# Two stores and a queue drain taken out of block ends, a lookup moved ahead of the keys, and one variance chain for two

## The chip, the cores and the metric

The kernel runs on one core of a Trainium2 chip. The metric is the device time of one execution in microseconds (us). Three timed runs of the kernel before gave 2282.15, 2283.87 and 2286.86 us; the median is 2283.87 us.

## The reference

A graph of 2500 nodes with 256 features and 80000 edges, sorted by destination, goes through four stages, each added to its own input after a layer norm:

```python
edge_index = jnp.stack([src, dst])
x = x + _L0_gnn_ref(_layernorm(x), src, dst, ...)      # graph attention, 4 heads
x = x + _L0_ffn_ref(_layernorm(x)[None], ...)[0]       # 8 experts, 2 for each node
x = x + _L1_gnn_ref(_layernorm(x), edge_index, ...)    # graph transformer layer, 8 heads
x = x + _L1_ffn_ref(_layernorm(x)[None], ...)[0]       # 8 experts, the same 2 for all nodes
```

Both graph layers compute a score for every edge from a value of its source node and a value of its destination node, a softmax of the scores over the edges that end in one node, and the sum of the source nodes' feature rows weighed by it:

```python
scores = jax.nn.leaky_relu(e_s[edge_src] + e_d[edge_dst], NEG_SLOPE)
m = jax.ops.segment_max(scores, edge_dst, num_segments=N)
ex = jnp.exp(scores - m[edge_dst])
alpha = ex / jnp.maximum(denom[edge_dst], 1e-09)
agg = jax.ops.segment_sum(alpha[:, :, None] * h[edge_src], edge_dst, num_segments=N)
```

## The kernel before, in words

Nodes lie in 20 tiles of 128 (`NT`), edges in 625 tiles of 128. The program is a row of blocks. In a block each engine has its own instruction stream, and engines meet through semaphores alone. At the end of a block every engine meets the others at a barrier, and before it GpSimd (POOL) drains its queue of software DMAs. The blocks are:

1. `front` (barrier shown at line 256): norm, features and node scores of layer zero. It writes the table of feature rows and the 4 scores of each node as a destination (`dst_scores[0]`, line 314) to DRAM. SyncE's (SP's) last wait, line 315, is for all of these stores.
2. `edge_layer` of layer zero (line 3022), in three parts whose streams follow each other in one block: `edge_scores`, `edge_weights`, `pass_messages`.
3. `routed_experts` (line 1493): the first experts, then the features and node scores of layer one.
4. `edge_layer` of layer one, again line 3022, which starts with `clear_spent`: SP clears semaphores, and the other engines wait for it (line 136).
5. `transformer_dense` (line 2238) and `last_layer` (line 2572).

**Rows of an edge's source.** Every edge needs the feature row of its source. POOL fetches them with indirect DMAs, one for each tile of 128 edges. In an edge block POOL's stream is: gathers of quads of 8 tiles that are staged to DRAM for later (`gather_ahead`, line 936; SP writes them out at line 987), between the first four quads and the rest `place_scores`, then the gathers straight into the ring from which messages are made (`gather_quad`, line 894). Layer one stages its first three quads while the experts' block still runs.

**Scores.** An edge of the line of scores belongs to a node if it is the node's first edge. POOL scatters the destination's score to that place of the line with one indirect DMA for each tile of nodes (`place_score`, line 592), 20 in all for a layer, and then fetches the score with which each chunk of edges begins (`dst_start`, line 638) from `dst_scores`. The places are worked out once, in layer zero, by VectorE (DVE) in `place_first_edges`: 40 passes over 250 edges (line 582) and 4 short ones. Its result is waited for by `place_scores` of layer zero, line 624. In layer one, 8 of the 20 places are issued already at the end of the experts' block (`PLACED = 2`, times 4 tiles), once the scores of those nodes are there.

The source's score is looked up with matrix products: TensorE (PE) turns the node scores into `keys` (lines 774 to 785), DVE copies them out (line 738), DVE makes one-hot columns of the edges' ids (line 709), PE multiplies (line 769), and DVE takes the maximum (line 714). In layer zero `place_first_edges` stands between the first two one-hots and the first maximum.

**Waits of POOL in an edge block.** In `place_scores` every fourth place waits for `looked`, the number of lookups that PE has done (line 632); in layer one that is only the place of tile 16. The staged gathers after it wait for `looked` too (line 654), and for the store that frees their buffer. The gathers into the ring wait for the messages of an earlier quad (`summed`).

**Messages.** DVE multiplies a group of four tiles with its weights (line 1356) once SP has counted its rows as landed (lines 1270 to 1281), PE sums them into nodes (line 1375), and DVE adds the sums up (line 1351).

**Last layer.** DVE works out mean and variance from statistics that the block before left, in 7 linked instructions for tiles 0 to 7 and 7 more for tiles 8 to 19 (lines 2603 to 2609). ScalarE (ACT) takes a square root of each part (lines 2746 and 2748), and after the first one DVE takes the reciprocal (line 2616) and the shift (line 2617), after which ACT normalizes the early tiles (line 2751); the late tiles are DVE's (line 2622).

## Time and profile before

| | us |
|---|---|
| timed runs, median (range) | 2283.87 (2282.15 to 2286.86) |
| the profiled execution, its own time | 2272.28 |
| its span | 2270.3 |
| POOL busy | 1454.8 (64%) |
| DVE busy | 1639.3 (72%) |
| PE busy | 1578.6 (70%) |
| ACT busy | 835.9 (37%) |

Times in all views count from the start of the span. In the span the front ends at about 61, layer zero's edge block at 893, the experts' at 1181, layer one's edge block at 1998 and the dense block at 2117. The busy shares hide which engine is never free to start earlier: an indirect DMA is an instruction of 0.95 us on POOL, with 0.30 us before the next that count as idle. A name that ends in q (SPq, POOLq, DVEq) is an engine's sequencer, which issues, waits and drains.

### The profile page before, as it was taken

The numbers are of one execution on the slowest core, as the hardware profiler recorded it, in microseconds if no ns is written. First come the engines' busy times: TensorE is split into PE (matmuls) and PEld (weight loads), VectorE is DVE, ScalarE is ACT, GpSimd is POOL, SyncE is SP. The second block draws the span as 40 slices with busy tenths as digits, with TensorE's granted clock in tenths as the row PEclk, the third lists the DMA queues.
The fourth block names the chain that finished last, engine by engine and source line by source line (L and its number), as shares of the span: only waits on it lengthen the run. The fifth ranks groups of instructions, "written<-read, shape, count | busy, mean of one in ns | idle before, by whom it ended". The sixth has DMA issues, their size and how long they took to land. (4 is left out here: it accounts for less than half of the span.)

```text
span 2270.3 us, 38453 instructions
## 1 busy us (share of the span) xinstructions
PE 1578.6 (70%) x9905; PEld 1282.5 (56%) x9983; DVE 1639.3 (72%) x2677; ACT 835.9 (37%) x2138; POOL 1454.8 (64%) x1557
## 2 busy tenths in 40 slices
PE   4498135888756665588659999115688899769498
PEld 4477024666544444478647777114566676557387
DVE  7688834899755456677617888995588888696766
ACT  4365110000000001566313333125466777534554
POOL 4677777777777775618367777787777777700050
PEclk9699557999888777589779999657899999889799
DMA  5646644666433334345344666744566666330101
GB/s 165 222 127 222 203 150 140 205 219 198 141 106 106 107 107 140 116 145 175 123 137 138 203 199 224 243 158 129 185 222 199 222 213 209 107 106 1 47 10 37
DMA packets 132988, 346.47 MB, mean 153 GB/s; under 512 B 39881, under 2 KB 66521, under 8 KB 119347
## 3 DMA queue, kind: packets, MB, share of 16 engines
q0 software_dynamic: 66144, 180.94, 27.4%
q1 hardware_dynamic: 63407, 158.51, 19.8%
q10 hardware_dynamic: 3364, 6.16, 0.9%
q8 instruction: 31, 0.51, 0.1%
q14 instruction: 42, 0.34, 0.1%
HBM read 262.24 MB, written 83.28 MB: 152 GB/s over the span
## 5 line engine op out<-in xcount | busy, mean ns | idle before, releaser
L1356 DVE TENSOR_TENSOR ms_msg<-e_ring,ms_ps_w 128x1040 f32<-128x1040 f32 (+1 forms) x352 | 436.1, 1239 | 312.7 <-SPq L1281 307.9
L1375 PE MATMUL ms_ps_m<-ms_msg,ms_pick 128*128 128x260 f32 x1408 | 408.1, 447 | 196.9 <-DVE ms_msg L1356 112.9
L894 POOL DMA_INDIRECT e_ring<-table,e_index x465 | 440.2, 947 | 141.6 <-issue 137.9
L1375 PEld LDWEIGHTS ms_ps_m<-ms_msg,ms_pick 128*128 128x128 f32 x1408 | 304.0, 224 | 301.0 <-issue 247.2
L894 POOL DMA_INDIRECT e_ring<-table,l_index x369 | 359.5, 974 | 114.3 <-issue 111.4
L1375 PE MATMUL ms_ps_m<-ms_msg,all_xn 128*128 128x272 f32 x1408 | 362.2, 418 | 93.8 <-issue 75.4
L1375 PEld LDWEIGHTS ms_ps_m<-ms_msg,all_xn 128*128 128x128 f32 x1408 | 272.0, 200 | 183.9 <-issue 131.0
L936 POOL DMA_INDIRECT w_staged<-table,l_stage_index x256 | 262.7, 1026 | 89.6 <-issue 57.4
L769 PE MATMUL sc_ps_e<-sc_keys,sc_hot 125*128 125x100 bf16 (+1 forms) x3840 | 291.2, 230 | 20.9 <-DVE all_xn L714 17.1
L769 PEld LDWEIGHTS sc_ps_e<-sc_keys,sc_hot 125*128 125x128 bf16 x3840 | 255.9, 98 | 67.9 <-DVE all_xn L714 24.0
L671 ACT ACTIVATE sc_rows<-sc_ps_b 125x512 bf16<-125x512 f32 x320 | 173.2, 595 | 240.5 <-remote 110.3
L714 DVE TENSOR_REDUCE all_xn<-sc_ps_e 128x800 f32 (+1 forms) x240 | 235.9, 984 | 19.0 <-PE sc_ps_e L769 11.0
L1301 ACT ACTIVATE ms_ps_w<-all_xn 128x16 f32 x176 | 33.0, 187 | 562.8 <-DVE ms_msg L1356 562.2
L936 POOL DMA_INDIRECT e_ring<-table,e_stage_index x160 | 160.4, 1003 | 48.5 <-issue 42.8
L1351 DVE TENSOR_TENSOR all_acc<-all_acc,ms_ps_m 128x260 f32 (+1 forms) x352 | 148.4, 421 | 2.2 <-DVE all_acc L1351 1.3
L1342 DVE SCALAR_TENSOR_TENSOR ms_pick<-graph_dst_col,graph_tile_base,ms_ps_lane 128x512 f32<-128x512 f32 x176 | 130.2, 739 | 2.0 <-issue 1.5
L757 PE MATMUL sc_ps_b<-sc_pair,sc_which 128*128 (+1 forms) x242 | 82.3, 399 | 62.9 <-DMA sc_pair<-src_pair 45.0
L2738 POOL TENSOR_TENSOR all_xn<-all_xn,last_b 128x256 f32<-128x256 f32 x20 | 19.4, 1006 | 162.8 <-DVEq L2680 162.8
L1306 ACT ACTIVATE ms_gap<-graph_lane_row,ms_offset 128x128 f32<-128x128 f32 x352 | 119.8, 387 | 0.0
L709 DVE TENSOR_SCALAR sc_hot<-sc_rows,all_node_of 125x1024 bf16<-125x1024 bf16 x160 | 80.9, 507 | 33.5 <-PE sc_ps_e L769 29.1
L1314 ACT ACTIVATE all_xn<-ms_gap,ms_one 128x256 f32<-128x256 f32 x176 | 89.5, 508 | 0.0
L1342 DVE SCALAR_TENSOR_TENSOR all_xn<-graph_dst_col,graph_tile_base,ms_ps_lane 128x256 f32<-128x256 f32 x176 | 83.2, 473 | 0.3
(514 smaller groups left out, 2717.1 us busy)
## 6 DMA issues: line engine op xcount, KB each, us to landing
ahead<-w_staged SPq DMA_DIRECT2D x32, 1056.0 KB
e_ring<-ahead SPq DMA_DIRECT2D x32, 1056.0 KB
ahead<-e_ring SPq DMA_DIRECT2D x20, 1040.0 KB, 4.4
e_ring<-ahead SPq DMA_DIRECT2D x20, 1040.0 KB
e_ring<-table,e_index POOLq DMA_INDIRECT x465, 2.8
all_acc<-ahead SPq DMA_DIRECT2D x27, 256.0 KB, 3.4
ahead<-all_acc SPq DMA_DIRECT2D x27, 256.0 KB, 2.0
e_ring<-table,l_index POOLq DMA_INDIRECT x369, 2.8
```

The lines of the kernel that those rows point to most:

```text
L671: act.activation(rows[0:KEYS, q, half * HALF:(half + 1) * HALF], ps_b[(2 * q + half) % 4][0:KEYS, :], ACT.Copy).then_inc(rows_kept, 1)
L714: dve.tensor_reduce(edge[:, bass.ds(it * ITEM + sub * SL, SL), :], found, AX.X, ALU.max).then_inc(picked, 1)
L757: pe.matmul(ps_b[(2 * i + half) % 4][:, :], which[:, :], b[:, i, half * HALF:(half + 1) * HALF], start=True, stop=True).then_inc(spread, 1)
L769: mm = pe.matmul(ps_e[lane][:, t * SLOT:t * SLOT + C], hot[0:KEYS, q % HOTS, cols], keys[0:KEYS, part, :, :].rearrange("p g h -> p (g h)") ...
L894: pool.indirect_dma_start(out=g.ring[:, slot * QUAD + i // GT, i % GT, :], out_offset=None, in_=s.table[:, :], in_offset=bass.IndirectOffs ...
L936: pool.indirect_dma_start(out=stage.rows[:, b, t, :], out_offset=None, in_=s.table[:, :], in_offset=bass.IndirectOffsetOnAxis(ap=stage.ind ...
L1306: wide = act.activation(gap[:, t - OURS, :], s.lane_row[:, :], ACT.Abs, bias=offset[:, t:t + 1])
L1314: act.activation(pick[:, b, OURS:GT, :], gap[:, :, :], ACT.Relu, scale=-1.0, bias=one[:, 0:1]).then_inc(late_pick_ready, 1)
L1342: dve.scalar_tensor_tensor(out=pick[:, b, 0:OURS, :], in0=s.dst_col[:, bass.ds(group * GT, GT)][:, 0:OURS].unsqueeze(2).broadcast_to([P, O ...
L1351: dve.tensor_tensor(into, into, ps_m[(q - LATE) % DEPTH][:, 0:W], ALU.add).then_inc(added, 1)
L1356: dve.tensor_tensor(msg[:, b, :, 0:R].rearrange("p t (h o) -> p t h o", h=H), ring[:, bass.ds(slot, 1), :, :].rearrange("p a t (h o) -> p ...
L1375: mm = pe.matmul(ps_m[b][:, 0:W], pick[:, b, t, :], msg[:, b, t, :], start=t == 0, stop=t == GT - 1)
```

## The change

- The store of `dst_scores` counts on a semaphore of its own, `scores_out`, in both layers. The waits at the end of the front and of the experts' block no longer include it; POOL waits for it ahead of the `dst_start` gather.
- In layer zero, `place_first_edges` runs before DVE waits for the keys, and not after the first two one-hots.
- The experts' block ends without POOL's drain (`no_gpsimd_drain=True`), and 4 of the 20 places are issued in it, not 8 (`PLACED` 1 for 2).
- The last layer's variance is one chain over 20 tiles, followed by one square root and one reciprocal over 20 tiles.

```diff
@@ front, sync
-                sp.dma_start(node_view(s.dst_scores[0]), esed[:, :, H:2 * H]).then_inc(stored, 16)
-                sp.wait_ge(stored, 16 * (3 + NB))
+                sp.dma_start(node_view(s.dst_scores[0]), esed[:, :, H:2 * H]).then_inc(s.scores_out[0], 16)
+                sp.wait_ge(stored, 16 * (2 + NB))
@@ edge_scores, place_scores on gpsimd
+                pool.wait_ge(s.scores_out[1 if placed else 0], 16)
                 pool.indirect_dma_start(out=dst_start[:, :], out_offset=None, in_=node_dram[:, :],
@@ edge_scores, vector
             dve.memset(keys[:, 1:3, :, :], 0.0).then_inc(gap_set, 1)
+            if not placed:
+                place_first_edges(dve, Chain(dve, place_chain), s, near_flag, counted, place[:, :], present[:, :])
+                dve.sem_inc(first_edges, 1)
             dve.wait_ge(gap_set, 2)
             dve.wait_ge(moved, 1)
...
             for q in range(HOTS):
                 one_hot(q, q, True)
-            if not placed:
-                place_first_edges(dve, Chain(dve, place_chain), s, near_flag, counted, place[:, :], present[:, :])
-                dve.sem_inc(first_edges, 1)
@@ routed_experts
-    PLACED = 2
+    PLACED = 1
-        with nc.Block() as block:
+        with nc.Block(no_gpsimd_drain=True) as block:
...
-                sp.dma_start(node_view(s.dst_scores[1]), score[:, :, :]).then_inc(nodes_out, 16)
+                sp.dma_start(node_view(s.dst_scores[1]), score[:, :, :]).then_inc(s.scores_out[1], 16)
...
-                sp.wait_ge(nodes_out, 32)
+                sp.wait_ge(nodes_out, 16)
@@ last_layer, vector
-                for tiles in (early, late):
-                    variance(s.node_stats, tiles)
-                    dve.sem_inc(norm_var, 1)
+                variance(s.node_stats, slice(0, NT))
+                dve.sem_inc(norm_var, 1)
                 dve.wait_ge(norm_std, 1)
-                link(dve.reciprocal(rstd[:, early], std[:, early]))
+                link(dve.reciprocal(rstd[:, :], std[:, :]))
                 link(dve.scalar_tensor_tensor(out=shift[:, early], ...))
                 dve.sem_inc(shift_ready, 1)
-                dve.wait_ge(norm_std, 2)
-                link(dve.reciprocal(rstd[:, late], std[:, late]))
@@ last_layer, scalar
-                act.activation(std[:, early], var[:, early], ACT.Sqrt).then_inc(norm_std, 1)
-                act.wait_ge(norm_var, 2)
-                act.activation(std[:, late], var[:, late], ACT.Sqrt).then_inc(norm_std, 1)
+                act.activation(std[:, :], var[:, :], ACT.Sqrt).then_inc(norm_std, 1)
```

## Rows read from the trace of the kernel before

**Rows 1.** Waits of POOL, whole span: total us, times, longest us.

```profile
POOL e_ring L894 <- issue: 249.3, 815, 2.4
POOL w_staged L936 <- SPq L136: 10.7, 1, 10.7
```

**Rows 2.** Busy us (instructions) of each engine from 600 to 800 us.

```profile
600.00:800.00 200.00, 121.57 (x373) 92.44 (x373) 102.72 (x143) 8.81 (x47) 152.08 (x165) 0.79 0.39 107
```

**Rows 3.** Waits of DVE, whole span.

```profile
DVE ms_msg L1356 <- SPq L1281: 307.9, 92, 15.2
```

**Rows 4.** Timeline of POOL: ends of edge blocks (start, us, engine, line, [idle before]).

```profile
884.15 0.95 POOL L894 DMA_INDIRECT e_ring<-table,e_index  x1 [0.30 <-issue]
893.35 0.13 POOL L1497 IOTA moe_region<- 128x8 f32 x1 [8.26 <-POOLq L3022]
...
1989.97 0.94 POOL L894 DMA_INDIRECT e_ring<-table,l_index  x1 [0.30 <-issue]
```

**Rows 5.** Timeline of all engines around the end of the front.

```profile
52.44 0.36 SPq L313 DMA_DIRECT2D table<-front_h  x1
52.84 0.51 SPq L314 DMA_DIRECT2D dst_scores<-l_esed  x1
...
55.53 0.20 DVE L201 CAST l_parts<-front_rest 128x80 bf16<-128x80 f32 x1
61.59 2.86 SPq L698 DMA_DIRECT2D line<-l_low_fill  x5
...
62.64 2.13 POOL L936 DMA_INDIRECT e_ring<-table,e_stage_index  x1 [0.81 <-POOL e_stage_index L927]
```

**Rows 6.** Landing of the last store of line 313, then of line 314's.

```profile
DMA to landing us min/median/max: 3.2/3.2/3.2
...
DMA to landing us min/median/max: 8.3/8.3/8.3
```

**Rows 7.** Busy us of each engine, clock, DMA share, GB/s from 57 to 61 us.

```profile
57.00:61.00 4.00, 0.00 (x0) 0.00 (x0) 0.00 (x0) 0.00 (x0) 0.00 (x0) 0.50 0.00 0
```

**Rows 8.** Timelines of DVE and POOL around the end of the experts' block.

```profile
1165.10 0.24 DVE L201 CAST l_parts<-all_acc 128x160 bf16<-128x160 f32 x1
...
1164.66 0.96 POOL L592 DMA_INDIRECT line<-all_score,graph_first_edge  x1 [0.30 <-issue]
...
1169.76 0.97 POOL L592 DMA_INDIRECT line<-all_score,graph_first_edge  x1 [0.30 <-issue]
1181.44 2.39 POOL L936 DMA_INDIRECT w_staged<-table,l_stage_index  x1 [10.71 <-SPq L136]
```

**Rows 9.** Waits of POOL from 1197 to 1216 us.

```profile
POOL w_staged L936 <- PE sc_ps_e L769: 2.1, 1, 2.1
POOL line L592 <- PE sc_ps_e L769: 0.9, 1, 0.9
```

**Rows 10.** Layer zero: the keys, the passes of line 582, the first place.

```profile
75.77 0.47 DVE L738 CAST sc_keys<-sc_ps_e 100x300 bf16<-100x300 f32 x1 [11.34 <-PE sc_ps_e L784]
...
L582 DVE TENSOR_SCALAR_CACHE_REDUCE sc_near_flag<-all_acc,all_node_of x40: 464/468/471, 76.9 to 92.3; 128x250 bf16<-128x250 int32 x40
...
104.78 1.01 POOL L592 DMA_INDIRECT line<-l_esed,graph_first_edge  x1 [0.30 <-issue]
```

**Rows 11.** Timeline of DVE, then of ACT, at the start of the last layer.

```profile
2118.87 0.18 DVE L2603 TENSOR_TENSOR last_mean<-all_node_stats 128x12 f32<-128x12 f32 x1
...
2120.45 0.20 DVE L2616 RECIPROCAL last_rstd<-last_std 128x8 f32<-128x8 f32 x1
...
2118.81 0.21 ACT L2746 ACTIVATE last_std<-last_var 128x8 f32<-128x8 f32 x1 [10.04 <-DVEq L2614]
```

**Rows 12.** Timelines of POOL and DVE inside `edge_weights`, layer zero and one.

```profile
271.62 1.17 POOL L936 DMA_INDIRECT e_ring<-table,e_stage_index  x1 [0.30 <-issue]
...
1524.05 8.58 POOL L894 DMA_INDIRECT e_ring<-table,l_index  x1 [0.30 <-issue]
...
1528.79 3.01 DVE L1160 TENSOR_TENSOR all_acc<-all_acc,all_xn 128x640 f32<-128x640 f32 x4
```

More of the change, by code:

```diff
@@ L2874, in program @@
         s.filled = [ctx.enter_context(nc.semaphore(f"filled{layer}")) for layer in range(2)]
+        s.scores_out = [ctx.enter_context(nc.semaphore(f"scores_out{layer}")) for layer in range(2)]
         s.scattered = {tag: ctx.enter_context(nc.semaphore(f"scattered_{tag}")) for tag in ("sc0", "sc1")}
```

## The prediction

> **What bounds the kernel now.** The whole-span waits of POOL come first, because one row there is unlike the others: 815 gathers into the ring stood idle 249.3 us together, that is 0.306 us each, the same 0.30 us that every indirect DMA needs before it is issued [rows 1, 4]. So almost no gather waited for a free slot, for PE or for DVE. The windows say the same as a rate: from 600 to 800 us POOL is busy 152.08 us with 165 instructions, one in 1.21 us, while PE and DVE have 40% and 50% of the time free [rows 2]. The waits of DVE show the other side: 307.9 us of waiting for SP to report rows as landed [rows 3]. Both edge blocks, from 62.64 to 893 us and from 1181 to 1998 us, are therefore one string of POOL instructions with a period of 1.25 us. A block ends a fixed tail behind the last gather: that is issued at 884.15 in layer zero and at 1989.97 in layer one, and the next block begins near 893.3 and 1998 [rows 4]. What starts POOL's string later or puts an instruction into it costs its full length, and what only helps DVE or PE costs or gains nothing. The second thing to read is where the string starts: at the two block ends in rows 5 and 8.
>
> **The front's end.** The last table store is issued at 52.44 and lands after 3.2 us, at 55.64; the score store is issued at 52.84 and lands after 8.3 us, at 61.14; DVE's last copy ends at 55.73 [rows 5, 6]. SP's next DMA goes out at 61.59, 0.45 us after the landing, and POOL's first gather at 62.64, 1.50 us after it. Without the score store in the wait, DVE's end is the latest, so the block closes 61.14 - 55.73 = 5.4 us earlier; DVE also has to leave through its drain, for which I take 0.2 off: 5.2 us. The bounds are 4.4 us (a table store that lands a further 1 us late) and 5.4 us. The store stays in flight beside the next block. Behind it on SP's queue are the fills of the score lines, which POOL's places need; those are at 104.78 [rows 10], over 40 us later. The wait for it ahead of the `dst_start` gather, with all later staged gathers queued behind it, comes later still, so it is met and costs nothing. From 57 to 61 us no DMA engine moved anything [rows 7], so the store has no bandwidth to take from the gathers either.
>
> **`place_first_edges` ahead of the keys.** It moves 40 passes from 76.95 to 93.5 us (the passes of line 582 start between 76.9 and 92.3) to the place where DVE now idles 11.34 us for the keys [rows 10]. It takes about 16.7 us, so the keys leave DVE some 5.5 us later and the first maximum comes 16.7 - 5.5 = 11 us less a little, about 10 us, earlier. It issues no DMA. But who waits for it? POOL's first place stands at 104.78 behind 32 gathers, with 0.30 us before it: it did not wait for the places when they were ready at 93.6, and with the string 5.2 us earlier (99.6) it would not have either. The messages start earlier on DVE and then wait longer for rows. I take 0; the bounds are 0 and a gain of 10 us, the whole shift, if POOL were not the limit. Moving an engine off its idle time has no way to cost here, since the keys' 5.5 us are inside a lead of over 10 us.
>
> **The experts' end.** POOL issues the fourth place at 1164.66 (done 1165.62), the eighth at 1169.76 (done 1170.73), then does nothing for 10.71 us, until 1181.44; DVE ended at 1165.34 and waited too [rows 8]. With 4 places and no drain the last to arrive is POOL at 1165.62. From the close of the block to POOL's first gather I take the 1.50 us of the front (rows 5; the clearing of semaphores here may add 0.3): first gather at 1167.1, 14.3 us earlier than 1181.44. The four places that move across cost POOL 4 x (0.97 + 0.30) = 5.1 us in its string. That leaves 9.2 us. Then two waits go. In layer one the place of tile 16 had 0.9 us idle before it and the first staged gather after the places 2.1 [rows 9]; beyond the usual 0.30 that is 0.6 and 1.8 us of waiting for PE's lookups. Relative to the block's start POOL now arrives there 5.1 us later, and PE no later, so both are met: 2.4 us more. Sum: 9.2 + 2.4 = 11.6 us. The trace shows no barrier without the drain, so bounds: the least is that POOL needs its 10.71 us idle wherever the drain stands, and then only the waits go (places 5.1 us earlier, 5.1 us of places put back): 2.4 us. The most is 14.3 + 2.4 = 16.7 us, if the moved places fell into time in which POOL waits; the 815 gaps speak against that. I take 11.6, since the idle stretch starts when all work of POOL is issued and no DMA is due that the next block needs.
>
> **The last layer.** Seven instructions, of which the first starts at 2118.87, end before the reciprocal at 2120.45: 1.58 us for the second chain [rows 11]. It goes, but ACT's square root, which lay under it (0.21 us from 2118.81), is now waited for, with a hand-over of about 0.05 each way: 0.3 us. 1.58 - 0.3 = 1.3 us, as passes of 8 and of 12 columns both take 0.17 to 0.18 us and 20 columns will add a few hundredths. Bounds 1.0 and 1.5.
>
> **Sum.** 5.2 + 0 + 11.6 + 1.3 = 18.1 us. Against the profiled execution's own time: 2272.28 - 18.1 = 2254.2 us. The median of the timed runs is 2283.87, 11.6 us above that execution, and none of the parts is a matter of that difference; so I take the same 18.1 us off it: 2265.8 us.
>
> **Rivals.**
>
> *The starvation of POOL falls differently.* In `edge_weights` of layer one a single gather took 8.58 us, until DVE's 12 back-to-back passes of 0.81 us ended, 7.6 us more than the usual 0.95; beside the same 12 passes of layer zero the gathers took 1.17 us [rows 12]. There are three such series of passes in the kernel, one in layer zero and two in layer one, and one of them starved POOL. The change shifts POOL against DVE by 10 us in layer zero and by some 3 us in layer one, so the draw is made anew. One fewer: 2265.8 - 7.6 = 2258.2 us. One more: 2273.4 us. Two more: 2281.0 us. For a new draw speaks that it hangs on who comes first; against it, that most gathers slip between two passes at a cost of 0.22 us.
> The Trainium skill has a rule on it (SBUF — State Buffer, "SBUF: two separate sides"): VectorE and GpSimd share one port pair as an exclusive lock, and a DMA issued from GpSimd cannot have its descriptors written while VectorE holds it. By that rule the 8.58 us are the lock, and any shift can bring more of it; the row agrees for one series of three.
>
> *The drain comes back.* Nothing but its lower bound: experts' end 2.4 for 11.6 us, 2265.8 + 9.2 = 2275.0 us. For it speaks that the 10.71 us begin after the last issue and hold no work that the trace names; against it, that the block end at line 256 let POOL go on as soon as SP's store had landed.
>
> *The front's store still holds the start.* If the table's gathers or the ids' loads queue behind the store in flight, the 5.2 us come back: 2271.0 us.
>
> *POOL is not the limit in layer zero*, and the 10 us of the lookups arrive as well: 2256 us. Rows 1 speak against it.
>
> *Slower.* The same starvation, all over: the 36 passes of the three series (29 us at 0.81) and the 32 two-input passes of 1.3 us ahead of them (42 us) each shut POOL out. It decides from 18.1 + 4.6 = 22.7 us of added stall, three full series of 8 us or so; with 30 us added it is 2296 us. Only one series in three did so now.
>
> **How the numbers follow.** Forecast 2265.8: 0.50, with its own range 2261 to 2270. Starvation one fewer 0.13, one more 0.13, two more 0.05. Drain back 0.06. Front's gain lost 0.05. Layer zero's lookups count 0.04. Slower 0.04. A measurement of this kernel tells about 0.2% (4.6 us) from no change, so faster means below 2279.3. All cases but two more and slower lie there: 0.91 less a little for tails of the others, 0.88. Within 0.2%: 0.08; slower 0.04. The range of 8 in 10 takes the forecast, both single draws and the drain, with edges: 2256 to 2276.
>
> **What would show it.** POOL's first gather of layer zero near 57.4 and of layer one near 1181.44 - 14.3 - 5.2 = 1162; the last gather of layer zero near 879, and of layer one near 1973. POOL's places in layer zero with 0.30 us idle before them, though DVE's maxima start near 79. The two waits of rows 9 gone. The last layer's first normalized tile 1.3 us sooner behind the block's start. The prediction is wrong if POOL shows idle time beyond 0.30 us in either edge block, if the string's gathers grow longer, or if POOL stands at the start of layer one as it does in rows 8.

## The result, and the profile after

The first timing gave 2256.64 us (2250.20 to 2261.05, four runs) against 2283.81 us before: ratio 0.9878, 95% interval [0.9857, 0.9900]. Times 2283.81 us, that is 27.9 us less (22.8 to 32.7), where 18.1 us were forecast. Which chip it ran on is not on record; on two chips that were used later, where before took 2271.0 and 2270.0 us, the same kernel gave 0.9905 [0.9889, 0.9921] and 0.9918 [0.9904, 0.9931], so 21.6 and 18.6 us. The sign and the sizes of the parts came out close to the forecast, while one reason given for them did not hold. The time itself lies at the very edge of the stated range of 2256 to 2276 us: the median of 2256.64 just inside it, the ratio times 2283.81 (2255.95 us) just outside, and both 9 to 10 us below the forecast of 2265.8. Most of what follows is about why.

The profiled execution of after took 2250.20 us, its span is 2248.3 us: 22.0 us below the span of before (2270.3 us). What bounds it is unchanged. In the waits of POOL (total us, times, longest us) the gathers into the ring still wait for nothing but their own issue, 0.306 us each, as in [rows 1]:

```profile
POOL e_ring L895 <- issue: 249.8, 817, 2.4
```

*The front's end*, on all engines (start, us, engine, line, tile), answers to [rows 5]:

```profile
52.27 0.36 SPq L313 DMA_DIRECT2D table<-front_h  x1
52.67 0.51 SPq L314 DMA_DIRECT2D dst_scores<-l_esed  x1
...
55.35 0.20 DVE L201 CAST l_parts<-front_rest 128x80 bf16<-128x80 f32 x1
56.06 1.31 SPq L699 DMA_DIRECT2D line<-l_low_fill  x3
56.09 0.21 POOL L928 COPY e_stage_index<-graph_src_col 128x32 int32<-128x32 int32 x1 [12.04 <-POOLq L256]
...
57.10 2.14 POOL L937 DMA_INDIRECT e_ring<-table,e_stage_index  x1 [0.81 <-POOL e_stage_index L928]
```

SP goes on at 56.06, 0.5 us after DVE's last copy ends, while the score store, issued at 52.67, lands 7.8 us after its issue (the view of line 314), at 60.5, inside the next block. POOL's first gather is at 57.10 for 62.64: 5.5 us earlier, and the forecast named 57.4.

*The experts' end*, timeline of POOL, answers to [rows 8]:

```profile
1153.54 1.01 POOL L592 DMA_INDIRECT line<-all_score,graph_first_edge  x1 [0.30 <-issue]
...
1157.41 1.04 POOL L592 DMA_INDIRECT line<-all_score,graph_first_edge  x1 [0.30 <-issue]
1159.70 2.39 POOL L937 DMA_INDIRECT w_staged<-table,l_stage_index  x1 [1.25 <-SPq L136]
```

The idle 10.71 us of before are 1.25. In the waits of POOL from 1163 to 1200 us the two waits for PE's lookups of [rows 9] have become the 0.3 us of every gather:

```profile
POOL w_staged L937 <- PE sc_ps_e L770: 0.6, 2, 0.3
POOL line L592 <- PE sc_ps_e L770: 0.3, 1, 0.3
```

*Layer zero's keys*, answer to [rows 10]: the passes of line 582 (count, ns, first and last start), then timelines of DVE and of POOL's first place.

```profile
L582 DVE TENSOR_SCALAR_CACHE_REDUCE sc_near_flag<-all_acc,all_node_of x40: 367/468/470, 58.8 to 74.1; 128x250 bf16<-128x250 int32 x40
```

```profile
75.64 0.47 DVE L742 CAST sc_keys<-sc_ps_e 100x300 bf16<-100x300 f32 x1 [0.22 <-DVE graph_first_edge L587]
...
79.65 0.98 DVE L715 TENSOR_REDUCE all_xn<-sc_ps_e 128x800 f32 x1
...
99.63 1.01 POOL L592 DMA_INDIRECT line<-l_esed,graph_first_edge  x1 [0.30 <-issue]
```

DVE's idle 11.34 us are 0.22, the first maximum stands at 79.65 for 94.51, and POOL's place has 0.30 us before it as before.

*The last layer*, timeline of DVE, then of ACT, answers to [rows 11]:

```profile
2096.45 0.19 DVE L2604 TENSOR_TENSOR last_mean<-all_node_stats 128x20 f32<-128x20 f32 x1 [0.30 <-PEq L2239]
...
2098.29 0.28 DVE L2616 RECIPROCAL last_rstd<-last_std 128x20 f32<-128x20 f32 x1 [0.34 <-ACT last_std L2744]
...
2098.04 0.22 ACT L2744 ACTIVATE last_std<-last_var 128x20 f32<-128x20 f32 x1 [10.35 <-DVEq L2614]
```

Between the first variance instruction and the reciprocal lie 1.84 us. In the same view of before the first one is

```profile
2117.33 0.17 DVE L2603 TENSOR_TENSOR last_mean<-all_node_stats 128x8 f32<-128x8 f32 x1 [0.30 <-PEq L2238]
```

and the reciprocal is at 2120.45 ([rows 11]): 3.12 us. The part is worth 1.28 us, with the 0.34 us of the wait for the square root, now exposed, already taken off.

**Where the time went, stretch by stretch.** Each stretch is the distance between two instructions of POOL in its timeline. Before and after were profiled again later (before_again, whole_again, whole_third below); the mean is over two executions of before and three of after.

| stretch | before (2 executions) | after (3 executions) | difference of the means | forecast |
|---|---|---|---|---|
| start to the first gather | 62.6, 61.6 | 57.1, 57.4, 57.6 | -4.7 | -5.2 |
| first to last gather of layer zero | 821.5, 823.6 | 820.6, 820.9, 821.4 | -1.6 | 0 |
| to the first gather staged in the experts' block | 246.5, 244.3 | 245.7, 246.0, 242.9 | -0.5 | 0 |
| to the first gather of layer one's block | 50.8, 50.8 | 36.3, 36.4, 36.2 | -14.5 | -14.3 |
| to the first gather behind the places | 31.0, 31.2 | 34.0, 34.0, 34.5 | +3.0 | +2.7 |
| to the last gather of layer one | 777.5, 775.7 | 775.8, 776.6, 774.0 | -1.2 | 0 |
| to the end | 280.3, 281.6 | 278.9, 279.6, 280.1 | -1.4 | -1.3 |
| span | 2270.3, 2268.8 | 2248.3, 2250.9, 2246.8 | -20.9 | -18.1 |

The four stretches with a forecast other than zero add to -17.6 us for -18.1. The other 3.3 us lie in stretches that differ by up to 3 us between two executions of one kernel.

### The profile page after: what moved, and what is told of

It is laid out like the page before. It is cut to its first block and busy times, and to the rows that moved or that the text cites. A ratio compares the mean times of both kernels' runs of the same rounds, so it can differ in the third digit from the quotient of the medians.

```text
span 2248.3 us, 38446 instructions
## 1 busy us (share of the span) xinstructions
PE 1574.0 (70%) x9905; PEld 1275.9 (57%) x9983; DVE 1637.6 (73%) x2669; ACT 835.9 (37%) x2137; POOL 1452.6 (65%) x1557
## 5 line engine op out<-in xcount | busy, mean ns | idle before, releaser
L715 DVE TENSOR_REDUCE all_xn<-sc_ps_e 128x800 f32 (+1 forms) x240 | 236.0, 985 | 18.1 <-PE sc_ps_e L770 11.7
```

Source lines behind the costliest of these rows:

```text
L715: dve.tensor_reduce(edge[:, bass.ds(it * ITEM + sub * SL, SL), :], found, AX.X, ALU.max).then_inc(picked, 1)
```

## Experiments

The runs of one group below were made on one chip, and each is compared with runs of before on that chip.

### The whole again, and its parts one by one

whole_again is the changed kernel itself. front_alone, first_edges_alone and experts_end_alone are the kernel before with one part (in the first and the last of them POOL also waits for `scores_out` ahead of the `dst_start` gather, not shown):

```diff
 front_alone
-  sp.dma_start(node_view(s.dst_scores[0]), ...).then_inc(stored, 16)
-  sp.wait_ge(stored, 16 * (3 + NB))
+  sp.dma_start(node_view(s.dst_scores[0]), ...).then_inc(s.scores_out[0], 16)
+  sp.wait_ge(stored, 16 * (2 + NB))
 first_edges_alone
   dve.memset(keys[:, 1:3, :, :], 0.0).then_inc(gap_set, 1)
+  if not placed: place_first_edges(...)      (no more behind the one-hots)
 experts_end_alone
-  PLACED = 2
+  PLACED = 1
...
-  with nc.Block() as block:
+  with nc.Block(no_gpsimd_drain=True) as block:
...
-  sp.dma_start(node_view(s.dst_scores[1]), ...).then_inc(nodes_out, 16)
+  sp.dma_start(node_view(s.dst_scores[1]), ...).then_inc(s.scores_out[1], 16)
...
-  sp.wait_ge(nodes_out, 32)
+  sp.wait_ge(nodes_out, 16)
```

> The changed kernel once more, in five rounds. Its profiled run was 22.1 us below the profiled run of before (2250.2 against 2272.28), its timed runs 27 us below, and they lie at two levels, 2250 to 2252 and 2261, 10 us apart; the timed runs of before lie at 2282 to 2287, 11 us over its profiled run. Theory, two levels: both kernels have a stall of about 10 us that comes in some executions and not in others; then the runs here fall again at about 2251 and 2261 and the ratio lies between 0.986 (both kernels at one level) and 0.990 (as the traces). Rival, one level: the spread was chance of few runs; then they lie around one value, with 22 us, ratio 0.990.

Measured: 2250.57 us (2247.95 to 2252.96) for 2271.0 (2266.94 to 2278.73); ratio 0.9905 [0.9889, 0.9921], 21.6 us. The stall that the theory speaks of is a gather like the one of 8.58 us in [rows 12]. The two levels did not show here: one level, 5 us wide, 10 us under the upper one of the first timing. And before is at 2271, 13 us under its own first timing, and near its profiled 2272.28. So the level at which before lay in the first timing did not return here.

> The kernel before with only the front's part: the store of dst_scores[0] counts on its own semaphore, POOL waits for it ahead of the dst_start gather. Theory, the parts add: POOL's first gather at 57.1 for 62.64, 5.5 us off the time, ratio 0.9976. Rival, the draw: any shift of POOL against DVE moves the executions between the two levels, so the time falls by 0 or by 10 or 15 us, whatever the part.

Measured: 2262.81 us, ratio 0.9955 [0.9940, 0.9971]: 10.2 us (6.6 to 13.6), more than the 5.5 expected. The trace says what of it is the part: POOL's first gather is at 56.10, 6.5 us before that of the profiled before (and 5.5 before that of before_again). The remaining 2.8 us of the trace (span 2261.0) lie in other stretches, most of them (2.3) in layer one's gathers staged for later, which this part does not touch. 10 us is also the number of the rival, but no stall went in the traced execution: it has one gather of 8.57 us in layer one, as before has. Why the time fell by more than the start moved stays open.

> The kernel before with only place_first_edges moved ahead of the keys. Theory, POOL is the bound: 0 to 1 us off, ratio 0.9995 to 1.000, the places of line 592 with 0.30 us before them as before. Rival, the shift of DVE by 10 us counts: either through the lookups (10 us, ratio 0.9955) or by making the stall of the upper level rarer (up to 10 us, with runs at two levels).

Measured: 2268.74 us, ratio 0.9991 [0.9980, 1.0002]: 2.0 us, from 4.5 down to a loss of 0.5. The places keep their 0.30 us (first one at 103.81), so POOL did not wait for DVE's work in either order. The rival with 10 us is out.

> The kernel before with only the experts' end: no drain of POOL, 4 places for 8, the store of dst_scores[1] on its own semaphore. Theory, the parts add: 15.2 us earlier at the first gather of layer one, 3.0 back in the places, so about 12.3 us off, ratio 0.9946. Rival, the draw: layer one's series of passes meets POOL at another moment, and one stall of 7.6 to 10 us goes or comes: 22 us or 2 us off, ratio 0.990 or 0.999.

Measured: 2257.24 us, ratio 0.9934 [0.9915, 0.9953]: 15.0 us (10.7 to 19.3), for 12.3. From the first gather staged in the experts' block to the first of layer one's block 36.2 us for 50.8, to the first behind the places 34.4 for 31.0: 11.1 us less in the trace, near the 11.5 of the whole. But the gathers that are staged beside the lookups also went faster. The groups of POOL's instructions from 1215 to 1415 us (count, busy us, mean ns), first of before, then of this kernel (whose lines are shifted by two):

```profile
L936 POOL DMA_INDIRECT w_staged<-table,l_stage_index x148 | 155.2, 1048 | 44.4 <-issue 26.4 <-PE sc_ps_e L769 16.8 <-DMA w_staged<-table,l_stage_index 1.2
```

```profile
L938 POOL DMA_INDIRECT w_staged<-table,l_stage_index x153 | 153.2, 1001 | 46.1 <-issue 33.6 <-PE sc_ps_e L771 11.0 <-DMA w_staged<-table,l_stage_index 1.5
```

The same gathers take 1001 ns or 1048 ns in the mean; over the 182 from the places to 60 us ahead of the ring's first that came to 6.3 us between these two executions (the excess over 0.947 us each adds to 9.0 and 15.3). In the 16 traces of this study it lies between 8.2 and 17.7 us. Gathers of 1.20 us stand between such of 0.95 in it (28 of 181 in one trace, 71 of 188 in another), beside DVE's work on the lookups. That is a part of the spread of every time here.

The three ratios multiply to 0.9880, a larger gain than the whole's 0.9905 on the same chip. Each interval is 7 to 9 us wide, so this difference is not settled; the stretches of the traces are what separates the parts.

### The drain, the places and the stall

drain_kept, places_eight and adds_with_gaps are the changed kernel with one thing altered each, last_chain_alone is the kernel before with the last layer's part. They ran on a chip on which before took 2280.91 us (2274.20 to 2284.55). The changed kernel itself was not timed there; its ratio of 0.9905 is that of the group above.

```diff
 drain_kept (against after)
-  with nc.Block(no_gpsimd_drain=True) as block:
+  with nc.Block() as block:
 places_eight (against after)
-  PLACED = 1
+  PLACED = 2
 adds_with_gaps (against after): add_each in edge_weights
   head_op(h).then_inc(by_head, 1)
   heads_done[0] += 1
+  if self_loops:
+      dve.wait_ge(by_head, heads_done[0])
```

> The changed kernel with POOL's drain back at the end of the experts' block (4 places issued there, as changed). Theory, the drain costs its idle time wherever it stands: POOL idles 10.7 us for 1.25 before its first gather of layer one, so 9.5 us more than the changed kernel, ratio to before 0.9905 + 0.0042 = 0.995. Rival, the drain lies under the end of DVE's work: POOL ended 7 us behind DVE only through the 4 places more, and the moved places brought the gain; then 0 to 3 us more than the changed kernel.

Measured: 2268.84 us, ratio 0.9944 [0.9925, 0.9962], for 0.9950 forecast. POOL stands again, in its waits from 1160 to 1200 us:

```profile
POOL w_staged L937 <- SPq L136: 10.4, 1, 10.4
```

The stretch up to layer one's first gather is 45.5 us for 36.3: the drain costs 9.2 us although half the places are gone. The two stretches with the places together are 79.8 us, for 81.8 in the profiled before: with the drain in, moving four places brings 2 us, and the rest comes from removing the drain. The store of the experts' end was never put back alone. It is issued at 1156.36 in after, and in the trace of drain_kept it landed 3.4 us after its issue; in after that would be 1159.8, where DVE's last copy ended at 1157.9. By this estimate about 1.9 us of the gain at this end need the store's removal too.

> The changed kernel with 8 places issued in the experts' block, as before, for 4; no drain. Theory, POOL is one string: 5.1 us more ahead of the block's end and 5.1 less behind it; left are the two waits for PE's lookups, 0.6 and 1.8 us, which come back: 2.4 us more than the changed kernel. Rival, DVE's part of the block end is the bound there: the places beside it are free and the time falls by up to 5 us.

Measured: 2257.48 us (2248.16 to 2263.26), ratio 0.9901 [0.9879, 0.9923], not to be told from the changed kernel. The trace decides, and against my theory. POOL around the block's end:

```profile
1158.85 0.96 POOL L592 DMA_INDIRECT line<-all_score,graph_first_edge  x1 [0.30 <-issue]
1160.12 2.67 POOL L592 DMA_INDIRECT line<-all_score,graph_first_edge  x1 [0.30 <-issue]
1163.09 0.97 POOL L592 DMA_INDIRECT line<-all_score,graph_first_edge  x1 [0.30 <-issue]
1164.36 0.97 POOL L592 DMA_INDIRECT line<-all_score,graph_first_edge  x1 [0.30 <-issue]
1165.64 0.98 POOL L937 DMA_INDIRECT w_staged<-table,l_stage_index  x1 [0.30 <-issue]
```

and the first instructions of the next block on SP and DVE in the same trace:

```profile
1159.88 2.05 SPq L988 DMA_DIRECT2D ahead<-w_staged  x3
...
1160.10 1.76 DVE L725 MEMSET sc_pair<- 128x2048 uint32 x1 [1.52 <-SPq L136]
```

The other engines have left the experts' block at 1159.9, while three of POOL's eight places are still to run. Without the drain the barrier does not wait for POOL's queued instructions. It closes with DVE: SP's first instruction of the next block stands 1.30 us behind the end of DVE's last copy here (1158.58) and 1.30 us behind it in after (1157.88, SP at 1159.18), whatever POOL still has to do. So the string runs over the barrier without a gap: from the first staged gather to the one behind the places 69.4 us for 70.3 in the profiled after. The two waits for lookups do not come back, since POOL reaches them 3 places later in the block. Eight places are 0.9 us better than four once the drain is gone, by the traces; the time is too coarse to tell.

> The changed kernel in which DVE, in edge_weights of layer one, waits for the end of each of the passes of lines 1136 to 1161 that count on by_head before it starts the next. In every trace so far one gather of POOL took 8.57 us, until the last of 12 back-to-back passes of 0.81 us ended. Theory, back-to-back passes shut POOL out: a gap of about 0.1 us after each lets the gather in, its time falls to 1 to 2 us, 6.5 to 7.5 us off the changed kernel, ratio to before 0.9875. Rival, the gather waits for something else that ends there (its descriptors' ring, the DMA engines): it keeps its 8.57 us and the time stays, or rises by DVE's 3 to 5 us of gaps.

Measured: 2255.26 us, ratio 0.9890 [0.9872, 0.9908]. First the stall in after: POOL's gather, and the DVE passes around it.

```profile
1500.94 2.09 POOL L895 DMA_INDIRECT e_ring<-table,l_index  x1 [0.30 <-issue]
1503.34 8.58 POOL L895 DMA_INDIRECT e_ring<-table,l_index  x1 [0.30 <-issue]
1512.21 0.94 POOL L895 DMA_INDIRECT e_ring<-table,l_index  x1 [0.30 <-issue]
...
1502.19 3.01 DVE L1160 SCALAR_TENSOR_TENSOR all_xn<-all_xn 128x640 f32<-128x640 f32 x4
1505.13 3.01 DVE L1160 SCALAR_TENSOR_TENSOR all_acc<-all_acc 128x640 f32<-128x640 f32 x4
1508.08 3.01 DVE L1161 TENSOR_TENSOR all_acc<-all_acc,all_xn 128x640 f32<-128x640 f32 x4
```

Then adds_with_gaps at the same place, POOL and DVE:

```profile
1508.43 1.46 POOL L895 DMA_INDIRECT e_ring<-table,l_index  x1 [0.30 <-issue]
1510.20 1.41 POOL L895 DMA_INDIRECT e_ring<-table,l_index  x1 [0.30 <-issue]
1511.91 1.41 POOL L895 DMA_INDIRECT e_ring<-table,l_index  x1 [0.30 <-issue]
...
1507.38 3.41 DVE L1162 SCALAR_TENSOR_TENSOR all_xn<-all_xn 128x640 f32<-128x640 f32 x4
```

The gathers take 1.41 to 1.46 us, and none over 2 us is left in the trace beyond the first of each block: a gap of 0.1 us after each pass lets POOL in, so it is DVE's unbroken passes that shut it out. All four traces of kernels with such waits in layer one are without a stall, all twelve of kernels without them have one or two. (The Trainium skill, "SBUF — State Buffer", section "SBUF: two separate sides", calls the port pair of VectorE and GpSimd an exclusive lock, which some kinds of VectorE instruction take and hold for the whole instruction. The traces agree that one engine shuts the other out, but not for one instruction only: here a gather that was issued during the second pass stayed out until the twelfth had ended, 8.58 us, and got in after one pass as soon as there was a gap.) The time did not follow as far: ratio 0.9890 for 0.9875 expected. The trace has 5.3 us more than after in the gathers ahead of the ring (304.5 for 299.2) and 4.6 less in the ring's (471.9 for 476.5). Those beside the lookups alone account for 4.2 us more (excess 17.3 us for 13.1), the draw described above, and the gathers between gaps cost 0.46 us each over the 0.95, where after has 0.22 in the series that does not stall.

> The kernel before with only the last layer's part: one variance chain over 20 tiles, one square root, one reciprocal. Theory: the second chain of 1.58 us goes and 0.2 to 0.5 us of waiting for the square root comes, 1.1 to 1.4 us off from the first variance instruction to the end. Rival: the passes over 20 columns take longer than the 8 columns did and the square root's hand-over costs 1 us: nothing gained.

Measured: 2281.75 us in one run. From the first variance instruction (2127.66) to the reciprocal (2129.50) 1.84 us for 3.12, as in after. What the run is worth more for is that POOL was shut out twice. Its gathers beside the two series of 12 passes:

```profile
1503.42 9.73 POOL L936 DMA_INDIRECT w_staged<-table,l_stage_index  x1 [0.30 <-issue]
1513.45 1.18 POOL L936 DMA_INDIRECT w_staged<-table,l_stage_index  x1 [0.30 <-issue]
...
1523.32 8.87 POOL L894 DMA_INDIRECT e_ring<-table,l_index  x1 [0.79 <-POOL l_index L863]
```

The trace of drain_kept, which ran on this chip too, has the same pair (POOL, beside the series that start at 1494.71 and 1513.66):

```profile
1494.69 9.73 POOL L937 DMA_INDIRECT w_staged<-table,l_stage_index  x1 [0.31 <-issue]
1504.73 1.18 POOL L937 DMA_INDIRECT w_staged<-table,l_stage_index  x1 [0.30 <-issue]
...
1514.84 8.57 POOL L937 DMA_INDIRECT w_staged<-table,l_stage_index  x1 [0.30 <-issue]
```

Their executions took 2281.75 and 2275.48 us, the latter the longest of drain_kept's six (2261.72 to 2270.57 the others). A second stall is worth 9.73 - 0.95 = 8.8 us, less the some 1.3 us that six gathers of 1.17 us cost in the same series where it does not stall: 7.5 us. These two executions are longer by more than that, and in one place: from the first gather behind the places to the last of layer one they take 787.9 and 787.3 us, where before has 777.5 and after 775.8. That is 10.4 and 11.5 us; no other trace has over 777.6. The gathers beside the lookups were slow in both as well (17.0 and 17.7 us of excess).

### Gaps in the kernel before, cheaper gaps, and the edge blocks' ends

A third chip, before at 2271.87 us (2263.77 to 2277.56). before_with_gaps is before with the edit of adds_with_gaps; the other two alter after:

```diff
 gaps_between_lines: edge_weights, for each half of the heads
   for line in (full, src_line):
+      if self_loops: dve.wait_ge(by_head, heads_done[0])
       add_each(heads, ...)
+  if self_loops: dve.wait_ge(by_head, heads_done[0])
   add_each(heads, ... ALU.subtract)
 edge_blocks_undrained: edge_layer
-  with nc.Block() as block:
+  with nc.Block(no_gpsimd_drain=True) as block:
```

> The kernel before with the same gaps as in adds_with_gaps: DVE waits for the end of each pass that counts on by_head in layer one. So far one trace had one stall of 8.6 us and two had a second of 9.7 us, and the timed runs of both kernels spread over 10 us and more, those of adds_with_gaps over 4. Theory, the second stall comes in some executions and not in others and makes the spread: here no stall, a spread of 4 to 5 us, about 22 us above adds_with_gaps, that is some 2275 us where before's median is 2281, and about 2275 where it is 2271. Rival, the spread has other causes (memory, the clock): the runs spread over 10 us as those of before do.

Measured: 2270.52 us, ratio 0.9994 [0.9982, 1.0006]. No gather of the trace takes over 2.6 us, and beside the second series they take 1.33 to 1.46. The 12 runs spread over 6.0 us where 17 of before spread over 13.8, but before_again below, without gaps, spreads over 6.8, so on this chip the spread tells nothing. Nor is the level far lower, for two reasons. From 60 us ahead of the ring's first gather to 60 us behind it the gathers' excess over 0.947 us adds to 10.6 us, for 14.0 and 15.2 in the two traces of before: the one stall went, and the gathers between gaps took half of it back. And the other half went too, since POOL met a wait of a length that no other trace has, at its 41st gather into layer one's ring:

```profile
1562.06 1.17 POOL L894 DMA_INDIRECT e_ring<-table,l_index  x1 [0.30 <-issue]
1572.23 0.94 POOL L894 DMA_INDIRECT e_ring<-table,l_index  x1 [9.00 <-PE ms_ps_m L1377]
```

DVE makes its first message here 59.2 us after the ring's first gather, for 43.9 and 46.8 us in the two traces of before: POOL had come to the ring 5 to 8 us earlier, DVE came to its messages 7 us later, and the ring had no free slot. From the ring's first gather to its last it is 483.0 us for 476.3. So POOL waits for nothing only as long as DVE is close enough behind it; in combined below the same gather waited 0.76 us.

> The changed kernel with three waits in each of the two series of 12 passes of 0.81 us in layer one: DVE waits for its own last pass ahead of each four, not after each pass. Theory: a gather is shut out at most until the next wait, 3.2 us for 8.6, and the gathers behind it take 1.17 us where those between gaps took 1.42: 5 us off the changed kernel's one-stall executions (2245 where it has 2250) and a narrower spread. Rival, a gap every 3 us is met by chance only: the gather stays shut out for 8.6 us as before, the time too.

Measured: 2248.40 us (2245.37 to 2250.78), ratio 0.9890 [0.9873, 0.9907]. POOL beside the second series:

```profile
1511.62 1.34 POOL L895 DMA_INDIRECT e_ring<-table,l_index  x1 [0.30 <-issue]
1513.27 1.17 POOL L895 DMA_INDIRECT e_ring<-table,l_index  x1 [0.30 <-issue]
1514.73 1.29 POOL L895 DMA_INDIRECT e_ring<-table,l_index  x1 [0.30 <-issue]
```

Three waits, one ahead of each four of the twelve passes, are enough: 1.16 to 1.34 us, no stall, and the ring's stretch is 471.3 us for 476.5. The gain of 5 us is in the trace; its total hides it (span 2248.9), because the experts' block took 6.5 us more up to its first staged gather (243.0 us for 236.5), where this edit does nothing. In the other traces that distance lies between 233.7 and 239.2 us. Why it varies stays open.

> The changed kernel with the two edge blocks' ends also without POOL's drain. In the trace POOL drains from 878.6 to about 886.5 and the next instruction is 9.2 us behind its last gather. Theory: the block's end is then set by DVE's last sums, which end 1 us earlier than the drain: 1 us off in each of two blocks, 2 us in all, ratio 0.001 below the changed kernel. Rival, the drain held more: gathers land and messages are made while it lasts, and up to 5 us go from each.

Measured: 2251.97 us, ratio 0.9905 [0.9885, 0.9925]. The last gather of layer zero and the next block's first instruction on POOL:

```profile
878.64 0.94 POOL L895 DMA_INDIRECT e_ring<-table,e_index  x1 [0.30 <-issue]
886.87 0.13 POOL L1498 IOTA moe_region<- 128x8 f32 x1 [7.29 <-POOLq L3019]
```

That is 8.2 us apart for 9.2 in after: 1.0 us for the block, as expected, since DVE's last sums take nearly as long as the drain. At layer one's end nothing was gained, where 1 us was expected: DVE's first instruction behind it comes 8.1 us after the last gather (1970.49 to 1978.60), as in after (1969.41 to 1977.50). The times are too coarse to tell. At the experts' end there was no such cover.

### Before itself, the whole a third time, and the parts that paid together

The chip of the group before this one again, before at 2270.04 us (2261.88 to 2272.94). combined is after with 8 places, no drain at either edge block's end, and the waits of gaps_between_lines.

> The kernel before itself once more, profiled and timed. Theory, two stalls in some executions: its trace shows either one gather over 8 us in layer one and a time near 2270, or two and a time near 2280; its timed runs spread over 10 us or more. Rival, the stall's second does not make the level: a time near 2280 with one stall only, or near 2270 with two.

Measured: 2272.22 us (2268.48 to 2275.26), ratio 1.0014 [1.0003, 1.0024]. The profiled execution, 2270.58 us, has one stall (8.56 us), so it fits the lower level; one with two near 2280 was not met on this chip. The ratio says something else: the same kernel, built twice, differs by 3.2 us with an interval that leaves out zero. No difference of 3 us here should be read from ratios alone.

> The changed kernel a third time, beside before and beside the combined kernel on one chip. Theory: ratio to before 0.9905 (21.5 us), as the traces of the parts add to 22; with one stall near 2250 and with two near 2260. Rival, the first timing's 27 us (ratio 0.9878) was right: then the ratio falls below 0.989 again, and something is missing in the account of the parts.

Measured: 2250.32 us (2248.68 to 2253.52), ratio 0.9918 [0.9904, 0.9931]: 18.6 us. The first timing's 0.9878 lies outside this interval.

> The changed kernel with 8 places in the experts' block, no drain at the edge blocks' ends, and three waits in each series of 12 passes of layer one. Theory, the parts add: 0.9 us from the places (trace of places_eight against the changed kernel), 2 us from two block ends, 5 us from the stall: 8 us below the changed kernel, ratio to before 0.987. Rival, the shifts cancel (the stall's time comes back in more gathers of 1.2 to 2 us): 2 to 3 us below, ratio 0.9893.

Measured: 2244.36 us (2243.53 to 2246.32), ratio 0.9886 [0.9870, 0.9901]: 25.9 us below before and 6.0 us below the changed kernel on the same chip, where the parts promised 8 and the rival 2 to 3. In the traces, against whole_third's, the end of layer zero's block gives 0.9 us (8.3 for 9.2), the places 1.9 (from the first gather staged in the experts' block to the first behind the places 68.8 us for 70.7), the stall 5.1 (ring 471.4 for 476.5); the experts' block was 5.5 us longer in this execution. It is faster than both kernels.

## Why the prediction was wrong, point by point

**What bounds the kernel: right.** The string of POOL's gathers still waits for nothing, and every part acted through the moment at which the string starts or through instructions in it. How much room there is the forecast did not ask: before_with_gaps ran into a wait of 9.0 us for the messages.

**The front's end: right.** 5.5 us in the first trace, 4.7 between the means, for 5.2.

**place_first_edges: right at zero.** In first_edges_alone the first maximum stands at 84.01 for 93.5 and 94.5 in the two traces of before, and POOL's places kept their 0.30 us: 2.0 us by the ratio, with zero inside its interval.

**The experts' end: right in its sum (11.5 us for 11.6), wrong in one reason.** I had POOL as the last to arrive, at the end of its fourth place, with the moved places paid on both sides. places_eight shows that without the drain the barrier does not wait for POOL's queue; that POOL's fourth place and DVE's end fell within 0.3 us of each other ([rows 8]) hid this. The drain's price in the rivals, 9.2 us, is what drain_kept measured.

**The last layer: right.** 1.28 us for 1.3.

**The step that failed** is the one from the profiled execution to the median: "The median of the timed runs is 2283.87, 11.6 us above that execution, and none of the parts is a matter of that difference; so I take the same 18.1 us off it". The parts do not act on that difference, but it is not a constant either, and it was not the same for the two kernels: the timed runs of before lie 10 to 15 us above its profiled execution (2272.28), those of after 0 to 11 us above theirs (2250.20). The profiled before had one stall. Later runs put before at 2271.0, 2271.9 and 2270.0 us on two chips and at 2280.9 on another, and the only two traces with a second stall are from that last chip. So 2283.87 looks like a level of the upper kind, while the four timed runs of after lay at both, 2250.20 and 2252.36, 2260.93 and 2261.05.

The step between the levels fits the second stall. The two-stall execution of last_chain_alone, 2281.75 us, is 2283.05 with the 1.3 us of its part put back, in the midst of the first timing's 2282.15 to 2286.86; and 10.4 us, by which its stretch is longer, put on the 2250.20 of after give 2260.6. If before had two stalls in each timed run and after in half of them, the change of the median holds 19 to 22 us of the parts (as timed on the two later chips) and half of such a step, 5 us, on top: 24 to 27 us, inside the measured 22.8 to 32.7. The remaining 1 to 4 us of the 27.9 I cannot place.

I had this as a rival, *one fewer*, at 0.13 and 2258.2 us, and priced the draw at 7.6 us and as one between two kernels that then stay as they are. It looks like a draw between executions, and perhaps between chips, of which a single profiled execution 11.6 us below its median was a sign. The range ended at 2256 us, and should have reached down by a whole step below the forecast and some more for the rest of the spread, to 2252 or so.

That the second stall makes the upper level is supported and not shown: no trace exists of an execution of before or of after at that level. For it speaks, beside the sums above, that on the chip of the two traces the kernel with gaps spreads over 4.1 us, while before, drain_kept and places_eight spread over 10.4, 13.8 and 15.1, and that the traced execution of places_eight, with one stall, is its fastest (2248.16 of up to 2263.26). Against it speak that a chip may also differ in other ways (whether the profiled execution of before and its first timed runs were made on one chip is not on record, so the 11.6 us may be a step between chips), that the spread of before_with_gaps (6.0 us) is hardly smaller than that of before_again (6.8), and that the gathers beside the lookups alone spread over 9.5 us between executions.

**The rivals.** *The drain comes back* and *the front's store holds the start* are out by the rows above. *Layer zero's lookups* is out by first_edges_alone. *Slower* was never near: no trace of 16 has more than two stalls.

## What to carry to other kernels

Ask of each block end which engine's own last instruction closes it, and whether a drain or a store is waited for that the next block does not need: here the front's store was worth 5 us and the drain at the experts' end 9, and the same drain under a covered end 1 us or nothing. When one profiled execution lies clearly off the median of the timed runs, find what can switch between the two before carrying a forecast over, and let the range take in one switch. A chain that is the bound on GpSimd is worth protecting from long runs of short VectorE instructions by a wait every few of them, as long as the engine that frees its buffers stays close enough behind.

## What the runs showed of the hardware

- A POOL gather beside 12 back-to-back DVE passes of 0.81 us either took 1.17 us or stayed out until the last one had ended (8.56 to 9.73 us), in the same program. A wait for completion every four passes ended the second behaviour (1.16 to 1.34 us), one after each pass too (1.41 to 1.46 us).
- POOL's instructions that are already queued ran on across a block's end that has no drain: three scatters of 0.97 to 2.67 us were issued in the next block's time.
- POOL's drain at the end of the experts' block left 10.4 to 10.7 us of idle time before its next instruction, with 4 or with 8 scatters before it; without the drain it was 1.25 us.
- Two builds of one kernel on one chip differed by 0.14% [0.03, 0.24].
